# Attention over features: a new order of the sync engine's queue, and scores handed over head by head in two one-bank PSUM buffers

## The diff under test

In the queue of SP, a step's DMAs come in another order. The shift row of the second half now stands ahead of the residual's load, the spread of the reciprocals and the 12 loads of `stack`; the write of the reciprocals and their spread, which waits for that write, are separate, as are the loads of `x` and of the context. The reciprocals are taken on DVE at `t` = 7, not 5. After each wait of SP stands a `settle()`, which is a no-operation that counts a semaphore. The scores go to two PSUM tiles of one bank, one for each head of the pair; ACT takes the exponential of each tile by itself, and PE waits for each tile by itself.

```diff
-        ps_s = m.ps("ps_s", [P, 2, N], F32)
+        ps_s = [m.ps(f"ps_s{e}", [P, N], F32) for e in range(2)]
...
             def step(b, par):
+                first = fixed(b) and b == -1
+                if has(b - 2):
+                    store(b - 2)
+                if first:
+                    stack(b + 1, 1, 1 - par)
                 if has(b - 1):
                     values_out(b - 1, 3)
-                    gather(b - 1)
-                if has(b - 2):
-                    store(b - 2)
-                if has(b - 1):
-                    residual_in(b - 1)
                 if has(b + 2):
                     swap(b + 2, "q", 0)
                 if has(b - 1):
-                    reciprocals(b - 1)
-                if has(b + 1):
-                    stack(b + 1, 1, 1 - par)
+                    gather(b - 1)
+                if has(b + 3) and not (fixed(b) and b == -3):
+                    load_x(b + 3)
                 if has(b + 2):
                     swap(b + 2, "k", 0)
-                if has(b + 3) and not (fixed(b) and b == -3):
-                    load(b + 3)
-                if has(b + 2):
-                    write(b + 2, "q", 0)
+                if has(b - 1):
+                    reciprocals(b - 1)
                 if has(b):
                     values_out(b, 0)
                     shift_row(b, 1, par)
                 if has(b + 2):
+                    write(b + 2, "q", 0)
+                if has(b - 1):
+                    spread(b - 1)
+                    residual_in(b - 1)
+                if has(b + 2):
                     write(b + 2, "k", 0)
                     swap(b + 2, "q", 1)
-                    stack(b + 2, 0, par)
+                if has(b + 1) and not first:
+                    stack(b + 1, 1, 1 - par)
                 if has(b):
                     values_out(b, 1)
                 if has(b + 2):
                     swap(b + 2, "k", 1)
                     write(b + 2, "q", 1)
+                    stack(b + 2, 0, par)
+                if has(b + 3) and not (fixed(b) and b == -3):
+                    load_context(b + 3)
+                if has(b + 2):
+                    write(b + 2, "k", 1)
                 if has(b):
                     values_out(b, 2)
-                if has(b + 2):
-                    write(b + 2, "k", 1)
                 if has(b + 1):
                     shift_row(b + 1, 0, 1 - par)
...
-                until(pe, "ex", SLOTS * b + t)
                 for e in range(2):
+                    until(pe, "ex", 2 * SLOTS * b + 2 * t + e - 1)
                     at = slice(64 * e, 64 * e + ROWS + 1)
-                    last = nc.tensor.matmul(ps_s[:, e, :], kst[par][at, j, P * mc:P * mc + P], qst[par][at, j, :],
-                                            start=True, stop=True)
-                last.then_inc(s["p2"], 1)
+                    nc.tensor.matmul(ps_s[e][:], kst[par][at, j, P * mc:P * mc + P], qst[par][at, j, :],
+                                     start=True, stop=True).then_inc(s["p2"], 1)
...
-                act.wait_ge(s["p2"], SLOTS * b + t + 1)
                 if pr == 0:
                     until(act, "pv", GROUPS * b + k - 1)
-                nc.scalar.activation(pt[k % 2][:, 2 * pr:2 * pr + 2, :], ps_s[:], ACT.Exp,
-                                     scale=SCALE).then_inc(s["ex"], 1)
+                for e in range(2):
+                    act.wait_ge(s["p2"], 2 * SLOTS * b + 2 * t + e + 1)
+                    nc.scalar.activation(pt[k % 2][:, 2 * pr + e, :], ps_s[e][:], ACT.Exp,
+                                         scale=SCALE).then_inc(s["ex"], 1)
...
-                    if t == 5 and has(b - 1):
+                    if t == 7 and has(b - 1):
                         reciprocals(b - 1)
```

## The computation

```python
q = rotary(Wq @ layernorm(x) + bq);  k = rotary(Wk @ ctx + bk);  v = Wv @ ctx + bv     # 256 x 512 each
prob = softmax(q^T k / 4)              # for each batch and head, 512 x 512
x = x + tanh(g_xattn[0]) * (Wm @ (prob @ v) + bm)
```

## Where the time went without the edit

| What | Before |
|---|---|
| time, median of 3 runs (range) | 3240.7 us (3235.51 to 3246.93) |
| the profiled execution's own time, its span | 3240.13 us, 3238.3 us |
| busy over the span: PE, DVE, ACT, POOL | 78%, 64%, 51%, 44% |
| busy from 400 to 600 us (this stage): PE, DVE, ACT, POOL | 161.54, 142.41, 128.06, 107.58 us of 200 |
| granted clock of PE from 400 to 600 us | 0.92 |
| one ACT copy of 512 columns from PSUM (L464), in the timeline at 500.70 us | 0.59 us |
| one DVE reduction of the maxima (L559), mean | 1223 ns |

### Its profile

One profiled execution on the slowest core, in us unless ns is written; L12 is line 12 of the kernel. 1 busy time (PEld: TensorE's weight loads), 2 busy tenths in 40 slices (PEclk: granted clock), 3 DMA queues, 4 the chain that ended last, 5 costly groups with the idle time before them and its releaser, 6 DMA issues. The chain is left out here.

```text
span 3238.3 us, 49506 instructions
## 1 busy us (share of the span) xinstructions
PE 2517.9 (78%) x15736; PEld 1036.6 (32%) x15736; DVE 2073.9 (64%) x2663; ACT 1646.1 (51%) x1906; POOL 1422.7 (44%) x1171
## 2 busy tenths in 40 slices
PE   3878787887887213999956999999999871299998
PEld 0212221221211012444432444444444320155554
DVE  3866776776774296888866554555555414688886
ACT  1656665665666155887841343343434330166665
POOL 6556555645641133555523333424334221166664
PEclk7988998998998656999988999999999985599999
DMA  4354344344432231121132233333333314111121
GB/s 129 103 138 125 108 132 141 117 125 140 121 110 70 96 100 31 59 68 62 59 108 72 78 111 113 101 97 110 110 112 105 87 63 186 46 59 62 61 61 53
DMA packets 271764, 309.85 MB, mean 96 GB/s; under 512 B 39664, under 2 KB 182704, under 8 KB 270384
## 3 DMA queue, kind: packets, MB, share of 16 engines
q1 hardware_dynamic: 271664, 308.59, 31.2%
HBM read 195.70 MB, written 95.42 MB: 90 GB/s over the span
## 5 line engine op out<-in xcount | busy, mean ns | idle before, releaser
L559 DVE TENSOR_REDUCE a_mx<-a_ps_m 128x2 f32<-128x1024 f32 x512 | 624.1, 1223 | 192.4 <-PE a_ps_m L387 191.5
L477 ACT ACTIVATE a_pt<-a_ps_s 128x1024 f32<-128x1024 f32 x512 | 523.9, 1023 | 360.1 <-PE a_ps_s L401 358.7
L2254 DVE TENSOR_REDUCE c_mx<-c_ps_m 128x2 f32<-128x512 f32 x512 | 345.7, 689 | 219.9 <-PE c_ps_m L2002 212.1
L2157 ACT ACTIVATE c_pt<-c_ps_s 128x1024 f32<-128x1024 f32 x256 | 262.2, 1025 | 349.6 <-PE c_ps_s L2029 349.6
L401 PE MATMUL a_ps_s<-a_qst,a_kst 49*128 49x512 f16 x1024 | 209.8, 406 | 191.7 <-DMA a_qst<-a_shift 132.4
L2381 POOL TENSOR_TENSOR c_ob<-c_ob,c_rb 128x1024 f32<-128x1024 f32 x16 | 37.7, 2354 | 579.0 <-DMA c_rb<-c_recip 544.4
L412 PE MATMUL a_ps_o<-a_pt,a_vt 128*32 128x512 f32 x2048 | 291.1, 642 | 0.7 <-ACT a_od L464 0.4
L2000 PE MATMUL c_ps_m<-c_kst,c_qst 96*128 96x512 f16 x512 | 199.5, 390 | 37.2 <-DVE c_mx L2254 35.8
L1633 POOL TENSOR_TENSOR fint_it<-fint_g,fint_v 128x512 f32<-128x512 f32 x128 | 163.2, 1275 | 141.9 <-ACT fint_g L1474 106.0
L401 PEld LDWEIGHTS a_ps_s<-a_qst,a_kst 49*128 49x128 f16 x1024 | 50.0, 93 | 541.5 <-ACT a_pt L477 358.9
L1253 POOL TENSOR_TENSOR fmx_it<-fmx_it,fmx_inv 128x2560 f32<-128x2560 f32 (+2 forms) x35 | 144.8, 4137 | 173.8 <-DVE fmx_inv L1191 173.8
(11 more groups left out here) (221 smaller groups left out, 4948.6 us busy)
## 6 DMA issues: line engine op xcount, KB each, us to landing
a_values<-a_od SPq DMA_DIRECT2D x64, 256.0 KB, 2.4
c_values<-c_od SPq DMA_DIRECT2D x64, 256.0 KB, 3.1
a_qst<-a_stack_q SPq DMA_DIRECT2D x192, 64.0 KB, 2.7
a_kst<-a_stack_k SPq DMA_DIRECT2D x192, 64.0 KB, 2.8
c_qst<-c_stack_q SPq DMA_DIRECT2D x192, 64.0 KB, 2.1
a_x_t<-x SPq DMA_DIRECT2D x16, 512.0 KB, 4.9
a_c_t<-ctx SPq DMA_DIRECT2D x16, 512.0 KB, 5.6
a_swp_q<-a_raw_q SPq DMA_DIRECT2D x64, 128.0 KB, 2.1
```

The lines of the kernel that those rows point to most:

```text
L477: nc.scalar.activation(pt[k % 2][:, 2 * pr:2 * pr + 2, :], ps_s[:], ACT.Exp, scale=SCALE).then_inc(s["ex"], 1)
L559: nc.vector.reduce_max(mx[:, qc, c, :, j % PR], ps_m[r % 2][:], axis=AX.X).then_inc(s["red"], 1)
L2157: nc.scalar.activation(pt[k % 2][:], ps_s[k % 2][:].rearrange("p e (r n) -> p (e r) n", n=S), ACT.Exp, scale=SCALE).then_inc(s["ex"], 1)
L2254: nc.vector.reduce_max(mx[:, qc, j:j + PAIRS + 1:PAIRS], ps_m[r % 2][:], axis=AX.X).then_inc(s["red"], 1)
```

## On the chip

The edit saved 4.0% of the run time.

The changed kernel takes 3108.77 us (median of 4 runs, 3105.3 to 3122.17) against 3240.48 us (median of 4 runs of the kernel before beside it): 0.9595 of the time, 95% interval 0.9564 to 0.9626. The profiled execution took 3122.17 us and is the longest of the four, so the trace shows 118 us of the 132 us that the medians show. The next stage's first instruction on DVE starts at 996.46 us, before at 1111.27 us: 114.8 us of the 118 lie in the first attention.

The account below looks back on a forecast made before the run. The prediction took PE to set the pace of the stage. From 3240.7 us it subtracted 132 for the wait and 24 for slow matmuls and added 16 for the first half's row: about 3100 us, range 3050 to 3165.

Parts of the forecast that it names:

- The wait at slot 16: PE's waits for the second half's shift row, 132.4 us over the first attention: nearly all would go.
- The forecast of the row itself: Second half's shift row in SP's queue: issued near 541 us, landing near 547, before its slot at about 549.
- The clock: PE's slow matmuls after the wait, some 1.5 us a step: 24 us in all would be saved.
- The first half's row: First half's shift row, with only four slots of room: may take back about 1 us a step, 16 us.
- The split scores: Scores and exponentials split by head: two slots take 3.0 to 3.2 us, so nothing within 25 us either way.

## Review

### Why the prediction was right, and where its reason was too short

**The time.** 3100 us was forecast, 3050 to 3165; 3108.77 us was measured, against 3240.48 us before.

**The main cause.** The sync engine works off its queue in order, and in the kernel before twelve loads of the stacked queries and keys, with waits ahead of them, stood in front of three DMAs that three engines needed: the shift row of the second half (for PE), the load of x (for DVE) and the swap of the key's rows (for POOL). Most of the gain comes from moving these three ahead: with them moved in the old order the kernel took 3132.93 us, 108 us of the 132 gained. With the whole new order and the scores not split it took 3103.46 us, 0.9612 of the time before (0.9577 to 0.9647); with the scores split in the old order 3238.93 us, a ratio of 1.0011 (0.9997 to 1.0025).

**The wait at slot 16 was taken for its own cause.** The prediction reasoned that PE waits 132.4 us at slot 16, where the second half of a batch begins, for that half's shift row because of the row's place in the queue, so that moving the row frees nearly all of it. The forecast of the row itself came true: in the changed kernel it goes out 0.17 us after ACT has copied it, and slot 16 starts 7.2 us later without a wait. But the step from the wait to the gain fails: with the row alone moved ahead of the twelve loads, the kernel took 3234.56 us, a ratio of 0.9999, and PE waited 125.1 us for DVE instead. DVE stood before the statistics of x, whose load was behind the same twelve; in the kernel before it had stood there 118.9 us, 103 of them beside PE's own waits. With row and load of x moved it was 3210.39 us, and POOL, which waited 129.7 us for the swapped key, held up PE and ACT. Only with the key's swap moved as well did the time fall to 3132.93 us. The forecast held because the change moved all three, two of them for reasons that the prediction does not have, and that is luck; from the same reasoning the row alone would have been forecast at about 3100 us too. The swap and the load of x were not tried each by itself, so the 30 and the 77 us are what each brings after the others, not shares of their own.

**The clock.** 24 us were forecast for slow matmuls after the waits. In the kernel before, the granted clock of PE was 0.56 from 558 to 562 us, behind a wait of 9.66 us: mostly the lower of its two levels, 1.2 in place of 2.4 GHz. From 400 to 800 us it was 0.92 before, 0.96 with the whole change and 0.98 with the new order alone. With the new order alone the values' products were busy 12.9 us less, the scores 6.9 and the maxima 5.6: 25.4 us in all, the size of the term. With the whole change the values' products were busy 10.1 us less; scores and maxima can't be compared there, since a stretched pair counts as busy.

**The first half's row.** 16 us were allowed for it; PE waited 39.8 us in the changed kernel, 30.6 with the order alone. This term was mis-sized. In the new order twelve stack loads stand near the end of the step, behind the write of a query that POOL finishes late; in one step they start at 518.94 us, and the row goes out behind them at 526.40 us, 2.1 us after ACT had copied it. With the row put ahead of them it came in time, but the context load came late, and the kernel took 3122.13 us.

**The split scores.** They were forecast to be worth nothing within 25 us, and brought no gain: two slots took 3.10 us before and 3.09 after. ACT does run while PE refills the other bank, but PE then waits for the second head's bank in the slots that hold values, and its own work of such slots follows that wait; this reason is read from the program and the timelines, and no run tests it. Whether the split costs a little stays open: in single executions the first attention is 8.8 us longer with it in the old order and 17.9 us in the new. The Trainium skill ("Perfetto Trace Analysis", section "Optimizing Scalar/DVE Operations") says that where ACT is not saturated but causes bubbles on other engines, "breaking up instructions may allow work to be completed sooner". Here it did not.

**The balance.** With the new order alone the first attention is 132.7 us shorter than before in the profiled executions (978.60 against 1111.27 us). There PE's wait for shift rows fell by 101.8 us, and with the 25.4 us of shorter matmuls that makes 127.2 us. With the whole change it is 114.8 us shorter; the wait fell by 92.6 us and the values' products by 10.1.

**What is open.** From the kernel with three DMAs moved (3132.93 us) to the new order alone (3103.46) there remain about 29 us between medians taken on two chips (23 us by their ratios to the kernel before). With three DMAs moved PE still waits 41.2 us at slot 16 for the second half's row and 1.8 us at slot 0; with the new order alone it waits nothing at slot 16 and 30.6 us at slot 0. SP's two waits ahead of that row (in the kernel with three DMAs moved, from 120 to 900 us, 69.7 us for the residual's store and 52.3 us for the reciprocals' write) do not appear in the trace of the new order alone; the first also holds up the query's swap, for which POOL waits 135.1 us there and 29.6 with the new order alone. So they fit the rest, but that was not isolated from what else the new order changes: the reciprocals taken on DVE two slots later, the places of the other DMAs, and a no-operation after each of SP's waits.

### What to carry to other kernels

A wait that ends last is not yet the cause: look at what the other engines waited for at the same moment, for if a second wait ends at nearly the same time (here 2.6 us earlier, 555.66 against 558.24 us), removing the first gains little or nothing. Where one in-order queue feeds several engines, sort it by what each engine needs next, move all the urgent entries ahead of the bulk loads together, and check what now stands behind them. Before splitting an instruction to overlap two engines, see whether one has to meet the other again within the same slot: here PE had to, and the split brought nothing.

### What the runs showed of the hardware

- Entries of a queue cost issue time as well as waits: in the changed kernel each stack load takes the queue of SP about 0.43 us and its successor starts 0.47 us after it, so twelve hold up what is behind them by 5.7 us (518.94 to 524.60 us). The Trainium skill ("DMA: Bandwidth & Descriptors", section "Issuing engines are not separate DMA queues") calls the sequencer's time for starting a DMA usually small relative to the DMA. Here one start takes 0.47 us and one such load 2.7 us from issue to landing, a sixth; but the starts add up, and twelve take twice as long as one load.
- After an idle stretch of about 10 us PE's scores took 0.61 us in place of 0.39 and the values' products behind them 1.93 in place of 1.07. After the shorter waits of the changed kernel the first scores mostly kept their 0.39 us, but the products behind them were often slow all the same: after 3.59 us of waiting 0.39 and 1.94 us, with a granted clock of 0.57 from 586 to 589 us; after 5.37 us 0.61 and 1.94 us.
- The scores of two heads, which lie on different rows of PE, run side by side when they start together: 0.39 us for the pair, as for one. With a bank for each, many pairs were stretched, to 0.66 us in the slots shown, in either order; with one tile for both, the pairs that took over 0.5 us (46 of 512 before, 15 with the new order) are those at the lower clock.
